# Recurrent layer: order of the preparation, and where the first eight tokens' values are spread

## What was changed

In the preparation the orders of PE's and ACT's work change: beta's product and Sigmoid go ahead of the values, then f, then the key norm's sum, Ln and Exp, and behind them the values' Silu and the gate's Sigmoid. The gate's product moves from banks 0 to 3 to banks 4 to 7. The spread of the first eight tokens becomes a part of the preparation, between the values' Silu and the gate's Sigmoid; `vm` is allocated ahead of the preparation for it.

```diff
+        TB = 8
+        vm = k.sb(st, "own_values", [D, 2, TB, NB, HW])
+        by_token = lambda ap: ap.rearrange("p (b t) -> p t b", t=S)
+
+        def spread(act, g):
+            for d in range(HW):
+                mv = act.activation(vm[:, g % 2, :, :, d], by_token(v[:, :])[:, g * TB:(g + 1) * TB, :], ACT.Copy,
+                                    scale=diag[:, d:d + 1])
+            return mv
 ...
                 def _(pe):                      # preparation
 ...
                     for c in range(NCH):
                         pe.wait_ge(k_moved, c + 1)
-                        pe.matmul(k.bank(4 + c), wt[:, 2, :], k.xn[:, ch(c)], start=True, stop=True).then_inc(v_ready, 1)
+                        pe.matmul(k.bank(4 + c), wt[:, 3, :], k.xn[:, ch(c)], start=True, stop=True).then_inc(b_ready, 1)
                     for c in range(NCH):
                         pe.wait_ge(low_moved, c + 1)
                         pe.matmul(k.bank(c), low2[:, 0, :], low[:, ch(c)], start=True, stop=True).then_inc(f_ready, 1)
-                    for c in range(NCH):
-                        pe.wait_ge(v_moved, c + 1)
-                        pe.matmul(k.bank(4 + c), wt[:, 3, :], k.xn[:, ch(c)], start=True, stop=True).then_inc(b_ready, 1)
-                    for c in range(NCH):
-                        pe.wait_ge(f_moved, c + 1)
-                        pe.matmul(k.bank(c), low2[:, 1, :], low[:, ch(c)], start=True, stop=True).then_inc(g_ready, 1)
                     for c in range(NCH):
                         pe.wait_ge(b_moved, c + 1)
                         pe.wait_ge(squared, c + 1)
                         pe.matmul(k.bank(4 + c), ones16[:, :], tmp[:, ch(c)], start=True, stop=True).then_inc(ss_ready, 1)
                     for c in range(NCH):
-                        pe.wait_ge(g_moved, c + 1)
+                        pe.wait_ge(logged, c + 1)
+                        pe.matmul(k.bank(4 + c), wt[:, 2, :], k.xn[:, ch(c)], start=True, stop=True).then_inc(v_ready, 1)
+                    for c in range(NCH):
+                        pe.wait_ge(f_moved, c + 1)
                         pe.wait_ge(met, c + 1)
                         pe.matmul(k.bank(c), ones16[:, :], tmp[:, ch(c)], start=True, stop=True).then_inc(dot_ready, 1)
+                        pe.wait_ge(v_moved, c + 1)
+                        pe.matmul(k.bank(4 + c), low2[:, 1, :], low[:, ch(c)], start=True, stop=True).then_inc(g_ready, 1)
 ...
                 def _(act):                     # preparation, behind q, k and low, each loop over the four chunks
-                    v: Silu; f: Sigmoid; beta: Sigmoid; gate: Sigmoid; tmp: Ln; tmp: Exp
+                    beta: Sigmoid; f: Sigmoid; tmp: Ln; tmp: Exp; v: Silu
+                    act.wait_ge(v_moved, NCH)
+                    spread(act, 0)
+                    gate: Sigmoid
 ...
                     def inject(n, s):           # the steps, PE
-                        pe.wait_ge(values_ready, n // TB + 1)
+                        if n >= TB:
+                            pe.wait_ge(values_ready, n // TB)
 ...
                 def _(act):                     # the steps
-                    for g in range(3):
-                        spread(g)
+                    for g in range(1, 3):
+                        spread_next(g)
                     for g in range(BATCHES):
                         if g + 3 < BATCHES:
-                            spread(g + 3)
+                            spread_next(g + 3)
                         move_out(g)
```

More of the change, by code:

```diff
@@ L2355, in _ @@
                     for c in range(NCH):
-                        act.wait_ge(v_ready, c + 1)
-                        act.activation(v[:, ch(c)], k.bank(4 + c), ACT.Silu).then_inc(v_moved, 1)
+                        act.wait_ge(b_ready, c + 1)
+                        act.activation(beta[:, ch(c)], k.bank(4 + c), ACT.Sigmoid).then_inc(b_moved, 1)
                     for c in range(NCH):
@@ L2360, in _ @@
                         act.activation(f[:, ch(c)], k.bank(c), ACT.Sigmoid).then_inc(f_moved, 1)
[L2361 to L2366, removed]
                     for c in range(NCH):
@@ L2372, in _ @@
                         act.activation(tmp[:, ch(c)], tmp[:, ch(c)], ACT.Exp, scale=-0.5).then_inc(rstd_ready, 1)
+                    for c in range(NCH):
+                        act.wait_ge(v_ready, c + 1)
+                        act.activation(v[:, ch(c)], k.bank(4 + c), ACT.Silu).then_inc(v_moved, 1)
+                    act.wait_ge(v_moved, NCH)
+                    spread(act, 0)
+                    for c in range(NCH):
+                        act.wait_ge(g_ready, c + 1)
+                        act.activation(gate[:, ch(c)], k.bank(4 + c), ACT.Sigmoid).then_inc(g_moved, 1)
                 @block.vector
@@ L2392, in _ @@
                         own(dve.tensor_tensor(key2[:, ch(c)], tmp[:, ch(c)], key0[:, ch(c)], ALU.add))
-        by_token = lambda ap: ap.rearrange("p (b t) -> p t b", t=S)
         def at_token(ap, n, s):
@@ L2410, in delta_rnn @@
             both = k.sb(st2, "update_sum", [D, 2, HB, HW])
-            vm = k.sb(st2, "own_values", [D, 2, TB, NB, HW])
             qs = k.sb(st2, "q_products", [D, 2, TB, NB, HW])
@@ L2489, in _, with spread_next @@
                 def _(act):
-                    def spread(g):
+                    def spread_next(g):
                         if g >= 2:
                             act.wait_ge(u_ready, 2 * TB * (g - 1))
[L2493 to L2496, removed]
+                        spread(act, g).then_inc(values_ready, 1)
                     def move_out(g):
```

## The computation

```python
q = silu(x @ Wq);  k = silu(x @ Wk);  v = silu(x @ Wv)
f = x @ Wf1 @ Wf2;  log_f = log_sigmoid(f)
beta = sigmoid(x @ Wbeta) * 2.0
# 8 heads of 16
k = k / sqrt(sum(k * k, -1) + 1e-6)            # the key norm
k_ = -beta[..., None] * k
# each token makes two steps: (g=log_f, a=k_*exp(log_f), k=0, v=0, q=0), then (g=0, a=k_, k, v, q)
def step(S, inp):
    g, a_t, b_t, k_t, v_t, q_t = inp
    bS = einsum('bhk,bhkv->bhv', b_t, S)
    S = exp(g)[..., None] * S + a_t[..., None] * bS[:, :, None, :] + k_t[..., None] * v_t[:, :, None, :]
    return S, einsum('bhk,bhkv->bhv', q_t, S)
gate = x @ Wog1 @ Wog2
y = o * sigmoid(gate)                          # then normed by head, and @ Wo
```

## Baseline

| what | value |
|---|---|
| device time, median of 3 (lowest to highest) | 4281.46 us (4281.41 to 4286.93) |
| the profiled execution's own time, its span | 4280.82 us, 4279.0 us |
| preparation, block of the steps | about 1958 to 2008.6, then to about 2324 us |
| busy, whole span: PE, DVE, ACT, GpSimd | 3767.8, 2280.2, 1844.5, 1364.9 us |
| mean granted TensorE clock | 0.938 |

### Its profile

One profiled execution on the slowest core, in us unless ns is written; L12 is line 12 of the kernel. 1 busy time (PEld: TensorE's weight loads), 2 busy tenths in 40 slices (PEclk: granted clock), 3 DMA queues, 4 the chain that ended last, 5 costly groups with the idle time before them and its releaser, 6 DMA issues. The chain is left out here.

```text
span 4279.0 us, 78952 instructions
## 1 busy us (share of the span) xinstructions
PE 3767.8 (88%) x29399; PEld 2352.0 (55%) x29399; DVE 2280.2 (53%) x4828; ACT 1844.5 (43%) x2793; POOL 1364.9 (32%) x869
## 2 busy tenths in 40 slices
PE   6998986779879999896898999999999978888788
PEld 2675765335457777453554455555555555554444
DVE  3778785622355555223996455554555355454633
ACT  4665653234444443345231234444444346555522
POOL 0554541000020000000663466767767622111200
PEclk7999996889989999898999999999999989999899
DMA  2222220011003322110000000000000000000076
GB/s 54 61 71 60 65 60 6 0 35 67 17 24 87 87 84 69 55 54 14 1 1 13 17 17 22 16 16 22 16 16 21 1 16 1 8 8 5 1 191 168
DMA packets 51608, 165.50 MB, mean 39 GB/s; under 512 B 18842, under 2 KB 20701, under 8 KB 51341
## 3 DMA queue, kind: packets, MB, share of 16 engines
q1 hardware_dynamic: 51469, 163.69, 13.8%
HBM read 162.41 MB, written 1.22 MB: 38 GB/s over the span
## 5 line engine op out<-in xcount | busy, mean ns | idle before, releaser
L1302 DVE TENSOR_REDUCE max_parts<-ps 112x3 f32<-112x1500 f32 x256 | 440.7, 1721 | 503.8 <-PE ps L1128 503.8
L1071 POOL TENSOR_TENSOR added_probs<-added_probs,probs_t 125x1792 f32<-125x1792 f32 x128 | 509.4, 3980 | 54.2 <-ACT probs_t L1279 44.6
L1279 ACT ACTIVATE probs_t<-ps 125x1792 f32<-125x1792 f32 x192 | 319.4, 1664 | 471.7 <-PE ps L1154 471.7
L1128 PE MATMUL ps<-keys_t,q_masked 32*112 32x500 f32 x1536 | 279.3, 617 | 42.5 <-DVE max_parts L1302 30.5
L1151 PE MATMUL ps<-q_masked,keys_t 32*125 32x224 f32 x3072 | 297.6, 369 | 1.9 <-ACT probs_t L1279 0.4
L1797 ACT ACTIVATE hidden<-ps,expert_w 128x448 f32<-128x448 f32 x272 | 172.2, 633 | 240.0 <-PE ps L1768 216.8
L2688 POOL TENSOR_SCALAR scores<-scores,top 112x1500 f32<-112x1500 f32 x32 | 178.0, 5563 | 305.6 <-DVEq L2913 305.6
L2428 POOL TENSOR_TENSOR faded<-state,work 128x256 f32<-128x256 f32 x112 | 125.7, 1123 | 446.4 <-DVE state L2530 352.9
L1154 PE MATMUL ps<-neg_max_rows,ones 1*125 1x224 f32 x3072 | 260.9, 349 | 0.0
L1768 PE MATMUL ps<-x_norm,expert_w 128*128 128x448 f32 x544 | 220.2, 549 | 16.1 <-DMA expert_w<-in_L0f_e 8.1
L1151 PEld LDWEIGHTS ps<-q_masked,keys_t 32*125 32x125 f32 x3072 | 171.5, 181 | 96.1 <-issue 51.4
(11 more groups left out here) (482 smaller groups left out, 7668.0 us busy)
## 6 DMA issues: line engine op xcount, KB each, us to landing
ctx_t<-in_ctx_t SPq DMA_DIRECT2D x64, 562.5 KB, 4.3
ctx_cols<-in_ctx_t SPq DMA_DIRECT2D x64, 562.5 KB, 4.4
ctx_r<-in_ctx_r SPq DMA_DIRECT2D x64, 509.2 KB
ctx_rows<-in_ctx_r SPq DMA_DIRECT2D x32, 509.2 KB
gate_rows<-gates_l SPq DMA_DIRECT2D x16, 896.0 KB, 5.4
expert_w<-in_L0f_e SPq DMA_DIRECT2D x9, 514.5 KB, 3.7
expert_w<-in_L1f_e SPq DMA_DIRECT2D x8, 514.5 KB, 3.6
ctx_r<-in_ctx_r SPq DMA_DIRECT2D x64, 59.1 KB
```

The source lines that it names most:

```text
L1071: pool.tensor_tensor(added[:, :, :, :], before, pt[:, u % 3], ALU.add).then_inc(units_added, 1)
L1128: mm = pe.matmul(k.bank(MAX_BANK + i % 3, 0, K3, p1=R), qm[group(g), par, at:at + R], kt[group(g), par, c * K3:(c + 1) * K3], start=True, ...
L1279: act.activation(pt[:, u % 3], score_banks(), ACT.Exp).then_inc(exp_done, 1)
L1302: dve.tensor_reduce(parts[:, par, 3 * w:3 * w + 3], k.ps[0:R, MAX_BANK:MAX_BANK + 3, 0:K3], AX.X, ALU.max).then_inc(tops_read, 1)
```

## Forecast, written ahead of the run

The prediction saw two chains ahead of the first step: DVE ending the preparation, and PE waiting for ACT's spreads. Gains of 5.8 + 10.3 = 16.1 us, 15.5 after a slow start, take 4281.5 to 4266 us, range 4259 to 4272.

## Timing with the edit

Change in run time: -0.4%.

| | before | after |
|---|---|---|
| device time, median of 11 runs each | 4281.46 us | 4263.42 us |
| lowest to highest | 4275.94 to 4290.69 | 4251.16 to 4277.21 |
| profiled execution's own time, span | 4280.82, 4279.0 us | 4260.86, 4259.1 us |
| mean granted TensorE clock, profiled execution | 0.938 | 0.940 |

The ratio is 0.996 (95% interval 0.9947 to 0.9974), which on 4281.46 us is 17.1 us less (11.1 to 22.7). The two medians are 18.0 us apart; gains with an interval are told by the ratio throughout. The forecast was 4266, from 4259 to 4272.

What follows compares the result with a forecast made beforehand.

Steps and rivals of the forecast that it cites:

- The start of the steps: Behind the block boundary: PE's first total starts about 1.4 us behind it, not 11.7, once values are spread early; 10.3 us.
- The preparation: Block ahead of the steps: Ln and Exp come earlier, DVE starts 6.4 us earlier, ACT ends the block 5.8 us earlier.
- a price on the slow start: PE's first totals behind the boundary: slow clock may last about a microsecond longer, cutting the gain from 16.1 to 15.5 us.
- The opposite outcome: Later work: half a per cent less TensorE clock costs about 11 us, leaving some 4278; within 0.2% 0.07, slower 0.02.

## Review

### Why the prediction was right

- **Main cause.** The kernel got 17.1 us faster because two waits of the recurrent layer went, and they add. The trace has 16.0 us of it. The preparation went from 49.57 to 43.71 us, because the key norm's Ln and Exp no longer stand behind the values and the gate on ScalarE's list, and VectorE waits for them less long. The block of the 56 steps went from 315.88 to 305.72 us, because TensorE no longer waits for ScalarE to spread the first eight tokens' values. Putting a pause of 24 ScalarE operations that nobody needs (15.7 us in the trace) into the changed kernel brought the time back to 4278.9 us, 0.9994 of before (0.9983 to 1.0004).
- **The start of the steps: 10.3 us forecast, 10.2 measured.** The forecast took TensorE's first totals (its sums of VectorE's products) from 11.7 us behind the block boundary, where ScalarE's sixteen spreads ended, to 1.4 us, where VectorE's products are ready. They stand at 1.43 us now. With the early spread alone, at the end of ScalarE's list in the old order, the block of the steps took 305.7 us and the kernel 10.3 us less than before (interval 4.3 to 15.8): this term needs nothing of the new order.
- **The preparation: 5.8 us forecast, 5.9 measured.** The forecast had Ln and Exp ahead of the values and the gate, so that VectorE, whose 28 operations ended the block, starts 6.4 us earlier (6.2, after the 0.15 us shift of the block's start), and ScalarE with two more table loads and the spreads ends last, at 2002.3. It ended at 2002.56, 0.6 us behind VectorE. That the sum came out to a tenth of a microsecond is in part luck: counted from the block's start the last engine ended 5.65 us earlier (49.07 to 43.42), and the other 0.21 are the boundary, which the forecast took as equal; the next block began 0.50 us behind VectorE's end before and 0.29 us behind ScalarE's end after. With the new order alone, and the spreads back behind the boundary, the kernel took 3.0 us less than before in one session (8.1 less to 1.7 more) and 8.1 us less in another (4.7 to 12.0), both with 6 us in their intervals. Two table loads of 1.28 us more cost nothing in that kernel, where ScalarE ended 1.3 us ahead of VectorE, and at most 0.6 us in the changed one.
- **The two parts together.** The early spread placed right behind the values' Silu, in the old order, stood ahead of Ln and Exp: the preparation grew from 49.6 to 61.4 us, the steps' block shrank by 10.2, and the kernel took 0.9993 of before (0.9979 to 1.0006). The order is what makes that place nearly free. The forecast charged ScalarE's list with the whole spread and left out that the gate's products wait for VectorE: with the order alone ScalarE waited 8.6 us for them, and the spreads fill these waits, so that they put its end off by 1.9 us against VectorE's and not by 10.8. At the end of the list, in the old order, the spreads ended 5.9 us before VectorE and were free as well.
- **The step that missed: a price on the slow start.** The prediction took off 0.6 us, because TensorE, slow for its first matmuls behind the boundary in both kernels (1.06 us a pair of matmuls), might stay so about a microsecond longer. In the changed kernel it didn't: the first pair at 0.59 us stands 2.4 us behind the first total (2006.66), before 3.0. And where it did, it cost nothing: with the pause, with the early spread at the end of the old list (twice), and with it behind the values' Silu, the first pair of 0.60 us or less came 3.4, 3.5, 4.3 and 4.2 us behind the first total, and the block took 305.7 us in all. The first totals came 10.29 us earlier and the block gained 10.16, so this term was 0.1 us.
- **The clock scatters, and it is no part of the change.** Eleven executions of the changed kernel lie from 4251.2 us (mean granted clock 0.943) to 4277.2 (0.937). In the profiled pair, 4.05 of the 19.9 us are behind the steps in code that is the same, 3.2 of them in the layer's closing block, which took 17.3 us before, 14.1 after, and 17.1 and 13.8 in two executions of one kernel. All behind the layer took 1937.2 us before, 1936.4 after, and 1936.2 and 1946.2 in those two executions.
- **The opposite outcome.** The prediction named a shift of the later work against the clock that eats the gain, half a per cent of the 2,260 us "behind the layer". That length is all behind the preparation, the steps with it; behind the layer are 1,937 us, of which half a per cent is 9.7 us. Single executions do scatter by as much, but the medians showed no such loss, and a shift back by 15.7 us cost 15.5 us.
- **What stays open.** The medians give 18.0 us and the trace 16.0. The difference is inside the interval (11.1 to 22.7), and no run here parts it from scatter. Nor is it shown that the order alone would give 43.2 us in the preparation at full clock, or the early spread alone 49.6: both profiled executions of each had a slow stretch there. That the two gains add is read from the block lengths; by time alone the parts give 13.3 or 18.4 us (3.0 or 8.1, and 10.3), on both sides of the 17.1.

### What to carry to other kernels

Behind a barrier, look at which engine starts idle and for what: work whose inputs are long ready belongs ahead of the barrier, on an engine that has slack there (here 10.8 us of ScalarE's work, in its waits, for 10.2 us of time). Within the block ahead, put first what the longest tail depends on, and count the other engines' lists up to the barrier; the place is free only as long as the one that moved doesn't become last, and here the two ended within 0.6 us of each other. Work put into an engine's waits costs only what stands over them, so look for the waits that a new order makes. When a gain is a few tenths of a per cent, read it from the lengths of the blocks that the change touches, and use the totals of many runs only to see that it arrives.

### What the runs showed of the hardware

**TensorE's clock fell in the midst of dense work in some executions and not in others.** With the new order alone, TensorE (PE in the rows) had been busy without a gap to speak of since the start of the preparation (7.82, 3.19, 3.27 and 3.67 us of matmuls, one behind the other), and its next eight matmuls, busy 6.30 of 6.30 us, ran at a granted clock of 0.52; in the changed kernel, with the same matmuls in the same order up to there, at 1.00. So the lower level, 1.2 GHz, isn't only what follows idling. The Trainium skill's "TensorE: Matmul & The Clock Gate", section "What's actually happening", has 1.2 GHz as the idle state and 2.4 GHz as the busy one. The start of the steps agrees (1.06 us a pair behind the barrier, 0.59 two microseconds on), the slow sums here don't, and there the measurement decides. In the eight profiled executions, of six kernels, the clock of the layer norm ahead, which is the same code in all, goes with it. Where it was 0.83 (three executions), eight matmuls in the middle of the preparation took 6.2 us; where it was 0.93 or 0.94 (two), 4.97; where it was 0.96 to 0.98 (three), none but the first sixteen and those behind VectorE's waits were slow. So the slow stretches seem to belong to the execution more than to the kernel; that is an order in eight traces and wasn't tested. Against the changed kernel the new order alone started VectorE 1.6 us later, and against the kernel before the early spread at the end of the old list 3.5 and 1.5 us later.

**A switch of ScalarE's table costs 1.3 us here.** Before, the values' last Silu ends at 1975.09, the load starts at 1975.11 and takes 1.28, and the Sigmoid starts at 1976.40. The Trainium skill's "ScalarE: Activation LUTs", section "What ACT_TABLE_LOAD costs", gives about 1283 ns for the load, which the trace shows, and about 1380 ns more for a drain, about 2.66 us in all, which it doesn't: from the end of the last function of the one set to the start of the next it is 1.31 us, and the measurement decides. By the page's figure, and as an estimate, the two additional loads would have put ScalarE's end, and with it the block's, 2.7 us later than it came.
